# A hybrid transformer block: the first attention's loads, fills and matmuls in another order

### What is the reference?

```python
def attn_a(x, W_q, W_k, W_v, W_o):              # 16 heads of 64, no softmax
    q, k, v = (x @ W.T for W in (W_q, W_k, W_v))  # each split into heads
    kv = einsum('bshd,bshe->bhde', k, v)
    out = einsum('bshd,bhde->bshe', q, kv) / sqrt(64)
    return out @ W_o.T                          # heads joined again

x = x + attn_a(layernorm(x), W_q, W_k, W_v, W_o)
x = x + ffn(layernorm(x), router_w, W1, b1, W2, b2)   # each token to 1 of 8 experts
x = x + attn_b(layernorm(x), ...)
x = x + ffn(layernorm(x), router_w, W1, b1, W2, b2)
```

### Which lines change?

- The four input groups are loaded first, then W_q, W_k, W_o and W_v; before, group 0 came first, then W_o, W_q and W_k, then groups 1 to 3, and then W_v.
- TensorE's and ScalarE's lists, and the banks' order with them, are rearranged: the transposes of group 0, AT, the transposes of group 1, G of the first sequence, the transposes of W_o, `halves` of the first sequence, C, the remaining transposes, `mixed`, G of the second sequence and the first projections, and then the second sequence.
- The transposes of attention (b)'s and the feed-forward block's small weights move from ahead of the first `mixed` to after the second sequence's projections and two transposes of the next layer norm.
- GpSimd waits for the 16 tiles of the first normalization before its long fills; the fill of minus ones, four memsets of two rows each, becomes one memset of the whole region and two that zero 32 rows each. It no longer waits for the stores of zeros; the zeros lie 128 columns lower. Of VALL only the column of ones is filled.

```diff
-            sp.dma_start(X[:, 0:4, :], xt[:, 0:4, :]).then_inc(x_loaded[0], 16)
-            sp.dma_start(wa[3].rearrange("p c d -> p (c d)"), Wo_a).then_inc(wa_loaded[3], 16)
+            for g in range(GROUPS):
+                sp.dma_start(X[:, 4 * g:4 * g + 4, :], xt[:, 4 * g:4 * g + 4, :]).then_inc(x_loaded[g], 16)
             for i in (0, 1):
                 sp.dma_start(wa[i], (Wq_a, Wk_a)[i].rearrange("(c p) d -> p c d", p=P)).then_inc(wa_loaded[i], 16)
-            for g in range(1, GROUPS):
-                sp.dma_start(X[:, 4 * g:4 * g + 4, :], xt[:, 4 * g:4 * g + 4, :]).then_inc(x_loaded[g], 16)
+            sp.dma_start(wa[3].rearrange("p c d -> p (c d)"), Wo_a).then_inc(wa_loaded[3], 16)
             sp.dma_start(wa[2], Wv_a.rearrange("(c p) d -> p c d", p=P)).then_inc(wa_loaded[2], 16)
...
-            pool.memset(arena[:, 9856:9856 + SLOTS // P * D], 0.0).then_inc(arena_zeroed, 1)
-            step(pool.memset(VALL[:, :, :, :, :], 1.0))
+
+            pool.wait_ge(xn_ready, TILES)
+            pool.memset(arena[:, 9728:9728 + SLOTS // P * D], 0.0).then_inc(arena_zeroed, 1)
+            step(pool.memset(VALL[:, :, :, :, HD:VW], 1.0))
             for i in range(2):
                 step(pool.memset(mh[i][:, :, :], 0.0))
                 step(pool.memset(KD[i][:, :, :], 0.0))
+            step(pool.memset(arena[:, 13952:16000], MINUS_ONES))
             settle()
-            pool.sem_inc(consts_set, 1)
-            pool.wait_ge(slots_zeroed, 48)
-            step(pool.memset(arena[:, 9856 + SLOTS // P * D:16000], 0.0))
+            for r in (32, 96):
+                step(pool.memset(arena[r:r + 32, 13952:16000], 0.0))
             settle()
-            for i in range(2):
-                for r in (0, 64):
-                    step(pool.memset(KS[i][r:r + M_ROWS, :, :], -1.0))
-            settle()
-            pool.sem_inc(consts_set, 1)
+            pool.sem_inc(consts_set, 2)
...
             gram(0)
+            for i in range(2):
+                k = bk.read(act, f"woT{i}")
+                act.copy(wo_t[:, 4 * i:4 * i + 4, :], PS[:, k, :].rearrange("p (a d) -> p a d", d=P)).then_inc(act_freed, 1)
             halves(0)
+            for i in range(4):
+                product("C", 1, i)
+            transposed(0, 2)
+            transposed(0, 3)
+            mixed(0)
             gram(1)
-            weights_b()
-            mixed(0)
-            halves(1)
             deviations(1, 0)
             deviations(1, 1)
+            halves(1)
             mixed(1)
             transposed(1, 0)
             transposed(1, 1)
             deviations(1, 2)
+            weights_b()
             deviations(1, 3)
...
+            pe.wait_ge(consts_set, 1)
+            transposes(0, 0)
+            pe.wait_ge(wa_loaded[0], 16)
+            pe.wait_ge(wa_loaded[1], 16)
+            products("AT", wa[1], wa[0])
+            transposes(0, 1)
             gram(0)
+            transpose_wo()
             halves(0)
+            pe.wait_ge(wa_loaded[2], 16)
+
+            after_act("woT1")
+            products("C", wa[2], wo_t)
+            transposes(0, 2)
+            transposes(0, 3)
+            mixed(0)
             gram(1)
-            weights_b()
-            mixed(0)
-            halves(1)
             project(0)
             project(1)
+            halves(1)
             mixed(1)
             project(2)
             project(3)
-
-            def ffn(f, k_ln):
+            transposes(1, 0)
+            transposes(1, 1)
+            weights_b()
```

More of the change, by code:

```diff
@@ L50 @@
 FLOOR = -1.0e38
+MINUS_ONES = float(np.array([0xBF80BF80], np.uint32).view(np.float32)[0])
 SINK_KEY = 3.0e38
@@ L347, in hybrid_block @@
         bk = Banks(ps_ready, {"act": act_freed, "dve": dve_freed})
-        PREP = ["woT0", "woT1"] + [f"AT{i}" for i in range(4)] + [f"C{i}" for i in range(4)]
-        for k in PREP:
-            bk.add(k, "act")
         def plan_xt(k):
@@ L380, in plan_ffn @@
                     bk.add(("gx", f, MAIN), "dve")
-        plan_xt(0)
+        bk.add(("xT", 0, 0), "act")
+        for i in range(4):
+            bk.add(f"AT{i}", "act")
+        bk.add(("xT", 0, 1), "act")
         bk.add(("G", 0), "act")
+        for k in ("woT0", "woT1"):
+            bk.add(k, "act")
         for i in range(4):
             bk.add(("U", 0, i), "act")
+        for i in range(4):
+            bk.add(f"C{i}", "act")
+        bk.add(("xT", 0, 2), "act")
+        bk.add(("xT", 0, 3), "act")
+        bk.add(("M", 0), "act")
         bk.add(("G", 1), "act")
-        for k in ("wbT0", "wbT1", "small"):
-            bk.add(k, "act")
-        bk.add(("M", 0), "act")
+        bk.add(("res", 0, 0), "dve")
+        bk.add(("res", 0, 1), "dve")
         for i in range(4):
             bk.add(("U", 1, i), "act")
-        bk.add(("res", 0, 0), "dve")
-        bk.add(("res", 0, 1), "dve")
         bk.add(("M", 1), "act")
@@ L396, in hybrid_block @@
         bk.add(("res", 0, 3), "dve")
-        plan_xt(1)
+        bk.add(("xT", 1, 0), "act")
+        bk.add(("xT", 1, 1), "act")
+        for k in ("wbT0", "wbT1", "small"):
+            bk.add(k, "act")
+        bk.add(("xT", 1, 2), "act")
+        bk.add(("xT", 1, 3), "act")
         plan_ffn(0)
@@ L510, in _ @@
             sp.dma_start(XS[0:whole * P, :].rearrange("(p j) d -> p (j d)", p=P),
-                         arena[:, 9856:9856 + whole * D]).then_inc(slots_zeroed, 16)
-            sp.dma_start(XS[whole * P:SLOTS, :], arena[0:SLOTS - whole * P, 9856:9856 + D]).then_inc(slots_zeroed, 16)
+                         arena[:, 9728:9728 + whole * D]).then_inc(slots_zeroed, 16)
+            sp.dma_start(XS[whole * P:SLOTS, :], arena[0:SLOTS - whole * P, 9728:9728 + D]).then_inc(slots_zeroed, 16)
             n = (TOKENS - ALWAYS) // P
             sp.dma_start(YS[ALWAYS:TOKENS, :].rearrange("(p j) d -> p (j d)", p=P),
-                         arena[:, 9856:9856 + n * D]).then_inc(slots_zeroed, 16)
+                         arena[:, 9728:9728 + n * D]).then_inc(slots_zeroed, 16)
             def ffn_io(f):
@@ L842, in transposed, with product @@
                 act.copy(XNT[:, 512 * g:512 * g + 512], PS[:, b, :]).then_inc(act_freed, 1)
[L844 to L857, removed]
+            def product(name, j, i):
+                k = bk.read(act, f"{name}{i}")
+                c0 = 1024 * (i % 2) + 512 * (i // 2)
+                act.copy(big[:, j, c0:c0 + 512], PS[:, k, :]).then_inc(act_freed, 1)
             def gram(b):
@@ L897, in weights_b @@
                 act.sem_inc(act_freed, 1)
+            act.wait_ge(consts_set, 1)
+            deviations(0, 0)
+            deviations(0, 1)
+            transposed(0, 0)
+            deviations(0, 2)
+            product("AT", 0, 0)
+            product("AT", 0, 1)
+            deviations(0, 3)
+            product("AT", 0, 2)
+            product("AT", 0, 3)
+            transposed(0, 1)
             gram(0)
+            for i in range(2):
+                k = bk.read(act, f"woT{i}")
+                act.copy(wo_t[:, 4 * i:4 * i + 4, :], PS[:, k, :].rearrange("p (a d) -> p a d", d=P)).then_inc(act_freed, 1)
             halves(0)
+            for i in range(4):
+                product("C", 1, i)
+            transposed(0, 2)
+            transposed(0, 3)
+            mixed(0)
             gram(1)
-            weights_b()
-            mixed(0)
-            halves(1)
             deviations(1, 0)
             deviations(1, 1)
+            halves(1)
             mixed(1)
@@ L1136, in mm, with transpose_wo, products @@
                 return pe.matmul(out_, lhsT, rhs, start=start, stop=stop, skip_group_check=True)
[L1138 to L1153, removed]
+            def transpose_wo():
+                pe.wait_ge(wa_loaded[3], 16)
+                for i in range(2):
+                    k = bk.fill(pe, f"woT{i}")
+                    for a in range(4):
+                        ins = pe.transpose(PS[:, k, P * a:P * a + P], wa[3][:, 4 * i + a, :], ident[:, :])
+                    ins.then_inc(ps_ready, 1)
+            def products(name, lhsT, rhs):
                 for i in range(2):
@@ L1174, in after_dve @@
                 pe.wait_ge(dve_freed, bk.nth[bk.index[key]])
-            for g in range(GROUPS):
-                transposes(0, g)
             def gram(b):
@@ L1193, in mixed @@
                 after_act(("U", b, 3))
+                if b == 0:
+                    after_act("C3")
                 k = bk.fill(pe, ("M", b))
@@ L1232, in _, with ffn @@
             project(3)
-            def ffn(f, k_ln):
+            transposes(1, 0)
+            transposes(1, 1)
+            weights_b()
+            def ffn(f, k_ln, done):
                 for g in range(GROUPS + 1):
-                    if g < GROUPS:
+                    if done <= g < GROUPS:
                         transposes(k_ln, g)
@@ L1240, in ffn @@
                         continue
+                    if f == 0:
+                        after_act("small")
```

(4 more changed lines are left out.)

### What did one profiled run look like?

How to read it: one execution, slowest core, us unless ns; L and a number is a source line. 1 busy time by engine, 2 the same in 40 slices (tenths; PEclk the granted TensorE clock), 3 DMA queues, 4 the chain that set the end, 5 groups by cost and what they waited for, 6 DMA issues and landing times. The chain is left out here.

```text
span 896.5 us, 17660 instructions
## 1 busy us (share of the span) xinstructions
PE 667.8 (74%) x5739; PEld 379.9 (42%) x5818; DVE 651.1 (73%) x1926; ACT 485.5 (54%) x1020; POOL 405.1 (45%) x753
## 2 busy tenths in 40 slices
PE   5953397378698898898898898897898897634960
PEld 4752274133244344444444444443443455522740
DVE  4269222469699999999999999999999965691311
ACT  4327033148476676676676676676775774270320
POOL 4213300617888865545555455454554530052005
PEclk9955599689899899999999999999998999555995
DMA  8600211347100090020220200300400023002113
GB/s 247 243 0 19 80 39 33 97 113 178 31 2 2 12 242 1 22 57 1 44 34 2 64 14 2 75 3 2 77 1 2 1 91 99 1 25 84 30 35 91
DMA packets 45089, 49.21 MB, mean 55 GB/s; under 512 B 4500, under 2 KB 35076, under 8 KB 44868
## 3 DMA queue, kind: packets, MB, share of 16 engines
q1 hardware_dynamic: 42948, 43.85, 18.8%
q0 software_dynamic: 2048, 4.20, 1.5%
HBM read 25.78 MB, written 16.74 MB: 47 GB/s over the span
## 5 line engine op out<-in xcount | busy, mean ns | idle before, releaser
L1763 DVE MAX8 top<-W1s 128x8 f32<-128x1024 f32 (+7 forms) x256 | 194.4, 760 | 12.4 <-POOLq L772 3.7
L1074 ACT ACTIVATE W2s<-PS 128x512 f32<-128x512 f32 x288 | 169.1, 596 | 58.6 <-PE PS L1136 55.9
L1136 PE MATMUL PS<-arena 128*128 128x256 bf16 (+7 forms) x896 | 187.1, 290 | 10.7 <-issue 6.2
L1765 DVE MATCH_REPLACE8 W1s<-top,W1s 128x1024 f32<-128x1024 f32 (+7 forms) x256 | 190.1, 742 | 0.0
L1778 DVE CUSTOM_DVE_ANT_0 larger<-PS,GAIN 128x512 bf16<-128x512 f32 (+7 forms) x256 | 108.8, 448 | 25.5 <-PE PS L1136 20.0
L1136 PE MATMUL PS<-W2s,VA 128*9 128x128 f32 x2304 | 112.8, 279 | 12.3 <-ACT W2s L1074 11.2
L1082 ACT ACTIVATE GAIN<-PS 128x512 f32<-128x512 f32 (+4 forms) x176 | 91.4, 519 | 36.7 <-PE PS L1136 21.8
L1136 PEld LDWEIGHTS PS<-arena 128*128 128x128 bf16 (+1 forms) x896 | 89.1, 113 | 51.2 <-issue 8.4
L1136 PE MATMUL PS<-ident_b,BIAS 128*128 128x512 bf16 x210 | 82.9, 395 | 2.3 <-ACT W2s L1074 2.0
L687 POOL DMA_INDIRECT XN<-YS,pos x32 | 30.3, 947 | 119.8 <-DMA YS<-arena 110.7
L806 POOL CAST mh<-mx 128x4 bf16<-128x4 f32 x64 | 12.9, 201 | 139.4 <-DVE mx L1778 139.2
(11 more groups left out here) (194 smaller groups left out, 1177.8 us busy)
## 6 DMA issues: line engine op xcount, KB each, us to landing
arena<-stacks SPq DMA_DIRECT2D x32, 192.0 KB
W1s<-in_L_ffn_W_dram SPq DMA_DIRECT2D x2, 2048.0 KB, 8.9
big<-big SPq DMA_DIRECT2D x32, 128.0 KB, 2.4
stacks<-arena SPq DMA_DIRECT2D x8, 384.0 KB, 2.6
XS<-arena SPq DMA_DIRECT2D x1, 2112.0 KB, 18.7
stacks<-arena SPq DMA_DIRECT2D x8, 256.0 KB, 2.9
arena<-XS SPq DMA_DIRECT2D x14, 128.0 KB, 2.4
YS<-arena SPq DMA_DIRECT2D x14, 128.0 KB, 1.8
```

What stands on the lines that cost most here:

```text
L1074: act.activation(PROB[n % 4], PS[:, 4 + n % 2, :], ACT.Exp, scale=HD ** -0.5).then_inc(prob_ready, 1)
L1136: return pe.matmul(out_, lhsT, rhs, start=start, stop=stop, skip_group_check=True)
L1763: dve.max(top8[:, :], kv).then_inc(top_step, 1)
L1765: dve.match_replace(kv, top8[:, :], kv, TAKEN).then_inc(top_step, 1)
```

### How fast was the old version?

| what | us |
|---|---|
| time, median of 3 runs (lowest to highest) | 897.98 (895.49 to 900.84) |
| time of the profiled execution, and its span | 898.24, 896.5 |
| TensorE matmul busy, share of the span | 667.8, 74% |
| VectorE busy, share of the span | 651.1, 73% |
| first input group's statistics begin | 3.84 |
| W_k landed, products of the weights begin | 10.03 |
| last tile normalized for attention (a) | 19.17 |
| first residual begins; VectorE idle before it | 38.09; 18.93 |
| projections of the second sequence end | 44.94 |
| normalization of group 0 for the feed-forward block (four tiles) | 2.77, from 42.10 |
| second sequence's first residual begins | 48.58 |
| last tile normalized for the feed-forward block | 54.91 |
| logits copied from PSUM | 60.62 |
| first positions of the routing; first scatter issued | 75.91; 76.94 |

### What was predicted before the run?

Up to the first feed-forward block's routing, TensorE's order of work, then VectorE's second layer norm, were taken to bound the kernel. 4.4 + 4.2 + 2.5, about 11 us, less 1 for later weights, gave 887 us (883 to 893, 8 in 10).

### What happened to the run time?

Faster: a run takes 0.62% less time than it did.

The kernel takes 892.69 us (median of eight runs, 890.73 to 894.35) against 897.92 us before; the ratio is 0.9938 with a 95% interval of 0.9918 to 0.9958. That is 5.2 us, where 11 were forecast.

The account below looks back on a forecast made before the run.

Parts of the forecast that it names:

- The step on the collision: While VectorE normalizes, GpSimd's narrow fills cost it 2.54 and 1.65 us; starting them after the first normalization gains about 4.2 us.
- The step on TensorE's order: TensorE before the second batch's projection: filled gaps (3.1 us) and moved small transposes (1.3 us) bring it 4.4 us earlier.
- The step on the clock: TensorE up to the logits: without the 3 us gap the clock holds at full; logits and two transposes gain 2.5 us.
- The allowance for later weights: At the loads: 1 us taken off the gain for weights that land later behind the whole input.
- The way to a slower end: W_q and W_k land 3 us later, fills still meet VectorE, zeroing holds back the scatter: about 903 us; slower 0.03.

### Why the gain was half of what was forecast

**What made the kernel faster.** Before, GpSimd's narrow fills ran just while VectorE normalized the first sequence for the feed-forward block; its two groups of four tiles took 2.77 and 3.66 us, where 1.12 us is usual, and the second sequence's residual stood behind them: TensorE's projections were under way from 42.89 us, the residual began at 48.58. After, the groups take 1.12 and 1.11 us, and the residual begins at 43.80 us, as soon as TensorE delivers. That is 4.78 of the 5.64 us by which the first scatter came earlier. The fills moved alone, in the kernel before, brought nearly all of it: 4.8 us (897.26 to 892.44 us), against 5.2 for the whole change. The new order of loads and work alone, with the fills where they were, brought 3.3 us (to 893.98 us): VectorE then normalized the first sequence before the narrow fills began. Two cures for one collision don't add up. The forecast counted the collision once, though; what it missed lies in the two steps below.

**The step on the collision held.** The forecast put its removal at 4.2 us. With the fills moved alone, the second sequence's residual came 5.06 us earlier, 0.84 of it because W_k landed earlier in that execution: 4.22 us. In the whole change it moved by 4.78.

**The step on TensorE's order failed.** It said that two waits of together 3.1 us and 1.3 us of small transposes come off TensorE's path, so that the second sequence's projections come 4.4 us earlier. Off the first sequence's path they came (its residual began 7.54 us earlier, some 3.5 us of it because the second sequence's `halves`, 3.60 us of matmuls, now stand behind the first projections and not ahead of them), but the second sequence's projections began only 0.28 us earlier. The reordering made a new wait, which the forecast didn't look for: ScalarE's list now had the second square root, which needs VectorE's statistics, ahead of the four copies that TensorE needs. TensorE waited 1.93 us; its next 32 matmuls ran partly at half clock and took 5.46 us in place of 3.74, another 1.72; and W_k, now behind the whole input, landed 0.54 us later. 4.4 - 1.93 - 1.72 - 0.54 leaves 0.21 us, where 0.28 was measured. With the copies put back ahead of the square roots the wait was 0.68 us, the matmuls took 3.84 us, and the kernel took 889.81 us. So ScalarE's order made 1.25 us of the wait; the other 0.68 us stayed, as the first projections no longer stand between `halves` and `mixed` on TensorE while ScalarE copies. Counted from W_k's landing, the second sequence's residual then came after 30.99 us, against 38.55 before: 7.56 us of the 4.4 and 4.2 that were forecast for it. The Trainium skill says (TensorE: Matmul & The Clock Gate, Architectural detail: the array is 16× 32×32, not 1× 128×128) that ScalarE takes its instructions strictly in their order; the trace agrees, with copies that lie idle until 34.70 us behind a square root at 34.49.

**The step on the clock failed in its condition.** It said that without the 3 us gap TensorE holds full clock through the logits, for 2.5 us. From the last normalization to the copy of the logits it took 4.66 us after, against 5.71 before: 1.05 us. The last sixteen logit matmuls took 3.42 us in both. The gap shrank but didn't go. The small weights, moved to this place, left TensorE idle for 1.79 us: ScalarE's last read of them ended at 48.56 us, the logits began at 48.70, and the clock fell just after 51 us. Leaving them where they were would not have been enough: with the fills moved alone, TensorE waited 2.42 us here for VectorE's normalization, and the sixteen took 3.42 us too. The size was right: with the gap filled by idle transposes, on top of the copies put first, the clock stayed full, the sixteen took 1.96 us, the stretch 3.05 us in place of 5.71 (2.66 us less), and the kernel 888.38 us. Its first scatter came at 67.68 us, 9.26 us earlier than before.

**The allowance for later weights** was 1 us; W_k landed 0.54 us later in the two traces compared above. It varies: in other traces it landed at 10.61, 10.89 and 12.01 us with the new order of the loads, and at 9.19 us with the old one. The forecast's terms, 11.1 us less this 1, give about 888 us and not 887. The way to a slower end didn't come about: the fills were over at about 27 us, VectorE's work began at 30.55. That the time still fell inside the stated 883 to 893 us, by 0.3 us, is owed to the width of that range: two of the three terms fell well short.

**What stays open.** Why the clock fell behind the wait of 1.93 us isn't shown: with the order alone, TensorE waited 1.94 us at the same place and its matmuls ran at full clock (3.84 us). And where the changed kernel was kept busy in that wait, the matmuls ran at full clock but the logits lost as much, and the time, 893.60 us, wasn't shorter. Each trace is one execution. The Trainium skill says (TensorE: Matmul & The Clock Gate, Part 1: The HAM clock gate) that the place at which the clock rises to full depends on when the kernel starts against a monitor that runs on its own, and so differs from run to run. If a fall depends on it too, the two traces that disagree fit that; no run here repeats one kernel's trace to show it.

### What carries over to other kernels?

When a list of work is reordered for one engine, go through the lists of the engines that serve it: an instruction that waits for a third engine, put ahead of a copy, hands its wait on to everybody behind. Before adding up the gains of two parts of a change, ask whether they remove the same wait; if one alone takes it away, the sum counts it twice: here the fills alone and the order alone gained 4.8 and 3.3 us, and together 5.2. And an early gain counts only at the point where the chains meet: here the first sequence came 7.5 us earlier, and the second one, which sets the end, didn't.

### What did the runs show of the hardware?

GpSimd's narrow fills hold up VectorE's normalization: eight of its instructions took 6.4 us, about two to each fill. The view of one tile's instructions, of before, from 42 to 49 us, and of the four fills (operation and count, shortest, median and longest in ns, first and last start):

```profile
L1550 DVE TENSOR_SCALAR XN<-X,meanvar,rstd x8: 622/1711/1903, 42.1 to 46.9; 128x128 f32<-128x128 f32 x8
```
```profile
L670 POOL MEMSET arena<- x4: 1794/1835/1837, 41.0 to 46.7; 2x2048 bf16 x4
```

The same instruction takes 336 to 345 ns from 34 to 37 us in after. Its median rose to 1711 ns, about the length of one fill. The Trainium skill says (SBUF — State Buffer, SBUF: two separate sides) that VectorE, in certain modes, and GpSimd share a pair of ports that is locked for a whole instruction and not split; the trace agrees, with a median of 1711 ns beside fills of 1835. VectorE's residual, which reads PSUM, was not held: with a fill of the whole region running it took 0.66 us, as at other times.

The size of a fill wasn't expected either: two partitions of 2048 bf16 elements took 1.84 us, 128 partitions of 2048 f32 elements 1.80 us. A narrow fill is no cheaper than one of all the partitions, so three fills took the place of five.

And 17 transposes that nobody reads, 2.08 us of TensorE's time in its wait ahead of the logits, made the stretch behind them 1.38 us shorter and the kernel 1.4 us faster (by medians taken on two chips). In the wait ahead of the second `mixed`, 2.02 us of the same brought nothing: 893.60 us, against 892.69 without.
